# Which half of the tokens plays which role in the 2x2 products of up and gate, with four buffers for the mixed activations and a first chunk mixed half by half

### Which function is being tuned?

```python
x = _layernorm(x + attention(x, Wq, Wk, Wv, Wo))          # 8 segments of 1024 tokens, causal, window 1024
# feed-forward part, 2048 -> 8192 -> 2048
h = fwht(x * SU_ug) / SCALE
x_up   = h @ W_up.T   * (Wscale_ug[:INTER] * SCALE)
x_gate = h @ W_gate.T * (Wscale_ug[INTER:] * SCALE)
z = silu(x_gate) * x_up
z = fwht(z * SU_dp) / SCALE                                # Walsh-Hadamard transform over 8192
y = z @ W_down.T * (Wscale_dp * SCALE)
out = _layernorm(x + y)
```

### What was edited?

Three things change. The order of the four results of a unit is turned, so that token half 0 comes out in the middle and half 1 at the end; with it the halves change roles in the block product (`b11`, `b21` are now half 1; `b12`, `b22` half 0). The z buffers and their semaphores are four for two, so `take_z` waits for the spill of four results ago. And chunk 0 is mixed half by half: the first sixteen `mix64` want only half 0 and wait only for the copies of half 0, the other sixteen want half 1 and wait for its copies; the first eight of these are evicted by ScalarE and VectorE in turn, where ScalarE did all. With that the first token difference `d1` of the down product wants 24 mixes, and `d2` all 32.

```diff
         m = 6 + 2 * n
-        seq += [(m + 1, 1), (m, 1), (m + 1, 0), (m, 0)]
+        seq += [(m + 1, 0), (m, 0), (m + 1, 1), (m, 1)]
     return seq
...
 QUARTERS = [(0, 0), (1, 0), (1, 1), (0, 1)]
+QUARTERS0 = [(0, 0), (0, 1), (1, 0), (1, 1)]
...
-    if c == 0 and j < 16:
+    if c == 0 and j < 24:
         return j // 2 + 1
-    return 32 * c + j - 7
+    return 32 * c + j - 11
...
     h_t = [at(f"hact{k}", (192 + k) * KB, 512, BF16) for k in range(2)]
-    z_t = [at(f"zt{k}", (194 + k) * KB, 512, BF16) for k in range(2)]
+    z_t = [at(f"zt{k}", (194 + k) * KB, 512, BF16) for k in range(4)]
...
     pU, pZ, pG = [bank[0], bank[1]], [bank[2], bank[3]], [bank[6], bank[7]]
-    pMix = [bank[2], bank[3], bank[4], bank[5]]
+    pMix = [bank[2], bank[3]]
+    pMix0 = [bank[4], bank[5], bank[2], bank[3]]
     bX, bY, bZ = [bank[0], bank[6]], [bank[1], bank[7]], [bank[4], bank[5]]
...
     cz_out, cz_in = sem("cz_out"), sem("cz_in")
-    zd_out = [sem("zd_out0"), sem("zd_out1")]
+    zd_out = [sem(f"zd_out{k}") for k in range(4)]
     zl_in = [sem(f"zl_in{q}") for q in range(4)]
...
     x2_in = [sem(f"x2_in{k}") for k in range(4)]
-    zs_out = [sem("zs_out0"), sem("zs_out1")]
+    zs_out = [sem(f"zs_out{k}") for k in range(4)]
...
             raw = [w93[slot_of[at_n + 2 * a + b]] for a in range(2) for b in range(2)]
-            b11, b21, b22 = xm3[0][:, 0:8, :], xm3[0][:, 8:16, :], xm3[1][:, 8:16, :]
+            b11, b21, b22 = xm3[1][:, 0:8, :], xm3[1][:, 8:16, :], xm3[0][:, 8:16, :]
             for a in range(2):
...
         def mix64(c, j):
-            half, kh = QUARTERS[j // 8]
+            half, kh = (QUARTERS if c else QUARTERS0)[j // 8]
             slot = 16 * half + 8 * kh + j % 8
             if c == 0:
-                if j == 0:
+                if j in (0, 16):
                     t.wait_ge(zl0_in, 64)
-                    t.wait_ge(zs_out[0], 32 * (128 - FAR) // 2)
-                    t.wait_ge(zs_out[1], 32 * (128 - FAR) // 2)
+                    t.wait_ge(zs_out[2 * half], 32 * (128 - FAR) // 4)
+                    t.wait_ge(zs_out[2 * half + 1], 32 * (128 - FAR) // 4)
                 if j < 2:
-                    t.wait_ge(sc_z, 127 + j)
+                    t.wait_ge(ve_c12, 2 * UNITS)
                 elif j < 4:
-                    t.wait_ge(ve_c12, 2 * UNITS)
+                    t.wait_ge(sc_z, 125 + j)
                 else:
-                    of = j - 4 if j < 18 else j - 2
-                    if of < 16 and of % 2 == 1:
+                    of = j - 4 if j < 16 else j - 2
+                    if of < 24 and of % 2 == 1:
                         t.wait_ge(ve_mix, of // 2 + 1)
...
                 t.wait_ge(sc_mix, evicted(c, j - 2))
-            out = pMix[j % 4 if c == 0 and j < 16 else j % 2]
+            out = pMix0[j % 4] if c == 0 and j < 16 else pMix[j % 2]
             t.matmul(out, hadB, zs3[c % 2][:, slot, :], start=True, stop=True).then_inc(pe_h, 1)
...
             for a in range(2):
-                if du == 0:
-                    t.wait_ge(ve_mix, 8)
-                else:
+                if du >= 1:
                     t.wait_ge(ve_z12, 2 * du - 1 + a)
...
             if du == 0:
-                t.wait_ge(sc_mix, evicted(0, 23))
+                t.wait_ge(sc_mix, evicted(0, 31))
             for a in range(2):
...
                 step(10 + a)
-            if du == 0:
-                t.wait_ge(sc_mix, evicted(0, 31))
             for a in range(2):
...
             s.wait_ge(pe_z, i + 1)
-            if i >= 2:
-                s.wait_ge(zd_out[i % 2], 16 * (i // 2))
-            if i >= FAR + 2:
-                s.wait_ge(zs_out[i % 2], 32 * ((i - FAR) // 2))
-            s.copy(out=z_t[i % 2][:, :], in_=pZ[i % 2]).then_inc(sc_z, 1)
+            if i >= 4:
+                s.wait_ge(zd_out[i % 4], 16 * (i // 4))
+            if i >= FAR + 4:
+                s.wait_ge(zs_out[i % 4], 32 * ((i - FAR) // 4))
+            s.copy(out=z_t[i % 4][:, :], in_=pZ[i % 2]).then_inc(sc_z, 1)
...
                 tiles = 64 if n == 15 else FAR
-                s.wait_ge(zd_out[0], 16 * tiles // 2)
-                s.wait_ge(zd_out[1], 16 * tiles // 2)
+                for b in range(4):
+                    s.wait_ge(zd_out[b], 16 * tiles // 4)
                 for half in range(2):
...
         def evict(c, j):
-            half, kh = QUARTERS[j // 8]
+            half, kh = (QUARTERS if c else QUARTERS0)[j // 8]
             s.wait_ge(pe_h, 32 * c + j + 1)
             s.copy(out=zs3[c % 2][:, 16 * half + 8 * kh + j % 8, :],
-                   in_=pMix[j % 4 if c == 0 and j < 16 else j % 2]).then_inc(sc_mix, 1)
+                   in_=pMix0[j % 4] if c == 0 and j < 16 else pMix[j % 2]).then_inc(sc_mix, 1)
...
                 if du == 0 and at_step == 0:
-                    for j in range(16, 24):
+                    for j in range(16, 24, 2):
                         evict(0, j)
...
         def token_sums():
-            b11, b21 = xm[0][:, 0:4096], xm[0][:, 4096:8192]
-            b12, b22 = xm[1][:, 0:4096], xm[1][:, 4096:8192]
+            b11, b21 = xm[1][:, 0:4096], xm[1][:, 4096:8192]
+            b12, b22 = xm[0][:, 0:4096], xm[0][:, 4096:8192]
             t1, t2, t3, t4 = [tsum[:, 4096 * k:4096 * k + 4096] for k in range(4)]
...
             activate(i0 + 3, bY[0])
-        for j in range(1, 16, 2):
-            half, kh = QUARTERS[j // 8]
+        for j in range(1, 24, 2):
+            half, kh = QUARTERS0[j // 8]
             v.wait_ge(pe_h, j + 1)
-            v.tensor_copy(out=zs3[0][:, 16 * half + 8 * kh + j % 8, :], in_=pMix[j % 4]).then_inc(ve_mix, 1)
+            v.tensor_copy(out=zs3[0][:, 16 * half + 8 * kh + j % 8, :], in_=pMix0[j % 4] if j < 16 else pMix[j % 2]).then_inc(ve_mix, 1)
...
                 if c == 0:
-                    v.wait_ge(ve_mix, 8)
-                    v.wait_ge(sc_mix, 8)
+                    v.wait_ge(ve_mix, 12)
+                    v.wait_ge(sc_mix, evicted(0, 22))
                 else:
...
             elif which == 2:
-                v.wait_ge(sc_mix, evicted(c, 23))
+                v.wait_ge(sc_mix, evicted(c, 23 if c else 31))
                 v.wait_ge(ve_t1, c + 2)
...
                     y.dma_start(out=zs3[0][2 * m + b:2 * m + b + 1, 16 * half:16 * half + 16, :],
-                                in_=z_t[i % 2][64 * b:64 * b + 16, :]).then_inc(zs_out[i % 2], 16)
-            y.dma_start(out=dz[half, m], in_=z_t[i % 2][:, :]).then_inc(zd_out[i % 2], 16)
+                                in_=z_t[i % 4][64 * b:64 * b + 16, :]).then_inc(zs_out[i % 4], 16)
+            y.dma_start(out=dz[half, m], in_=z_t[i % 4][:, :]).then_inc(zd_out[i % 4], 16)
...
         y.wait_ge(ve_h, 128)
-        y.wait_ge(zd_out[0], 16 * 64)
-        y.wait_ge(zd_out[1], 16 * 64)
+        for b in range(4):
+            y.wait_ge(zd_out[b], 16 * 32)
         for c in range(1, 4):
```

### Where does the old version spend its time?

How to read it: one execution, slowest core, us unless ns; L and a number is a source line. 1 busy time by engine, 2 the same in 40 slices (tenths; PEclk the granted TensorE clock), 3 DMA queues, 4 the chain that set the end, 5 groups by cost and what they waited for, 6 DMA issues and landing times.

```text
span 1779.0 us, 25647 instructions; the slowest of 8 cores (1765.6 to 1779.0 us)
## 1 busy us (share of the span) xinstructions
PE 1708.7 (96%) x8456; PEld 751.1 (42%) x8456; DVE 743.8 (42%) x1028; ACT 639.0 (36%) x1043; POOL 219.8 (12%) x326
## 2 busy tenths in 40 slices
PE   5999999999999999999999999999879999999995
PEld 2333333344444444444444444444324444444443
DVE  0134334226345434344443434343354655553374
ACT  0167777655412333333333333333233223131122
POOL 4000100009450000000000000000000000001000
PEclk9999999999999999999999999999989999999998
DMA  9625560626556665566557655566535564837515
GB/s 144 98 36 93 99 107 1 190 42 119 107 126 123 113 110 95 99 115 116 98 98 155 113 109 95 99 114 112 90 108 117 95 160 78 190 59 121 116 33 196
DMA packets 84750, 190.70 MB, mean 107 GB/s; under 512 B 11024, under 2 KB 44432, under 8 KB 82864
## 3 DMA queue, kind: packets, MB, share of 16 engines
q0 software_dynamic: 39696, 128.22, 42.8%
q1 hardware_dynamic: 44640, 57.17, 11.0%
q10 hardware_dynamic: 288, 3.67, 1.0%
HBM read 280.94 MB, written 29.36 MB: 174 GB/s over the span
## 4 chain that ended last, share of the span: by engine, by line
PE 89%; DMA 5%; issue 2%; ACT 2%; DVE 1%; POOL 1%; SPq 0%; ACTq 0%; DVEq 0%; POOLq 0%
PE ps L624 54%; PE ps L450 11%; PE ps L807 6%; PE ps L615 2%; PE ps L599 2%; PE ps L463 2%; PE ps L479 2%; DMA wkv<-wkv 2%; PE ps L692 2%; PE ps L482 2%; DMA zscratch<-zt 2%; PE ps L584 2%; PE ps L498 1%; PE ps L506 1%; ACT e L861 1%
## 5 line engine op out<-in xcount | busy, mean ns | idle before, releaser
L624 PE MATMUL ps<-tsum,wsum 128*128 128x512 bf16 x1392 | 305.3, 379 | 1.5 <-ACT u L950 1.5
L624 PE MATMUL ps<-xm,wgroup 128*128 128x512 bf16 x928 | 209.8, 379 | 0.0
L624 PEld LDWEIGHTS ps<-tsum,wsum 128*128 128x128 bf16 x1392 | 136.1, 98 | 166.0 <-issue 1.9
L861 ACT ACTIVATE e<-ps 128x1024 bf16<-128x1024 f32 x192 | 148.4, 808 | 62.4 <-PE ps L463 62.4
L624 PEld LDWEIGHTS ps<-xm,wgroup 128*128 128x128 bf16 x928 | 90.7, 98 | 109.4
L1135 DVE SCALAR_TENSOR_TENSOR hact<-ps,fmisc,silu 128x512 bf16<-128x512 f32 x70 | 52.5, 750 | 184.9 <-ACT silu L922 184.2
L450 PE MATMUL ps<-xbuf,wq 128*128 128x512 bf16 x512 | 126.5, 381 | 0.0
L1182 DVE TENSOR_TENSOR p<-ps,p 128x512 f32<-128x512 f32 x58 | 40.0, 691 | 197.2 <-PE ps L624 197.2
L450 PE MATMUL ps<-att,wo 128*128 128x512 bf16 x512 | 117.6, 379 | 0.0
L913 ACT CAST zt<-ps 128x512 bf16<-128x512 f32 x128 | 74.6, 583 | 116.8 <-PE ps L584 92.5
L922 ACT ACTIVATE silu<-ps,fmisc 128x512 f32<-128x512 f32 x70 | 48.1, 687 | 166.4 <-PE ps L624 133.8
(11 more groups left out here) (157 smaller groups left out, 2232.6 us busy)
## 6 DMA issues: line engine op xcount, KB each, us to landing
wgroup<-wu POOLq DMA_DIRECT2D x64, 512.0 KB, 7.7
wgroup<-wg POOLq DMA_DIRECT2D x64, 512.0 KB, 13.0
wgroup<-wd POOLq DMA_DIRECT2D x56, 512.0 KB, 8.3
zscratch<-zt SPq DMA_DIRECT2D x128, 128.0 KB, 4.7
zset<-zscratch SPq DMA_DIRECT2D x12, 1024.0 KB, 9.0
wq<-wq POOLq DMA_DIRECT2D x16, 512.0 KB, 7.0
wo<-wo POOLq DMA_DIRECT2D x16, 512.0 KB, 10.2
r<-x SPq DMA_DIRECT2D x8, 1024.0 KB, 11.8
```

The source lines that it names most:

```text
L624: mm = t.matmul(out, weights[:, k, :], moving[:, k, :], start=(first and k == 0), stop=(k == 7), skip_group_check=True)
L861: s.activation(out=e3[n % NE][:, :, c0:512], in_=pS[:, n % 2, :, c0:512], func=AF.Exp, scale=0.125).then_inc(sc_e, 1)
```

### What were the times without the change?

| | us |
|---|---|
| median of three runs | 1784.8 |
| lowest and highest run | 1781.91, 1940.17 |
| the profiled execution, its own time | 1780.57 |
| the profiled execution, span of the slowest core | 1779.0 |
| spans of the 8 cores | 1765.6 to 1779.0 |

### What was expected?

The prediction took TensorE to bound the kernel, busy for 96% of the span. Its terms, 9.4 + 2 + 1 - 1, gave 11 to 12 us off 1784.8, so 1773 us, between 1766 and 1781.

### Faster or slower?

About level: a run takes 0.42% less time than it did.

The changed kernel took 1776.3 us (median of six runs, 1772.93 to 1777.94). In some executions one die shows a lower clock and the time is longer; those are left out of the ratios and of the times given from here on. The ratio to the kernel before is 0.9958, with a 95% interval of 0.9941 to 0.9975: it is faster by 0.42%, some 7.5 us. The profiled execution took 1776.14 us; its cores' spans are 1761.1 to 1774.6 us, where they were 1765.6 to 1779.0 us. The slowest core is core 3 now.

A forecast was written before the change was run, and what follows sets the result against it.

The forecast's parts named there:

- the wait ahead of the first mix of chunk 0: Where results end and the down product begins: TensorE's 9.4 us wait for the last z copy goes.
- 2.9 us from issue to use: Half 0's last copy, issued at 1284.56, takes 2.9 us like the last copy needed, landing before the mixes can start.
- 1 us for the loads: Ahead of the first mix: 1 us given back, since copies share the queues with the spills and four weight loads.
- 2 us of stalls in the last units: TensorE's share of ScalarE's spill waits: 1.5 us ahead of a product go, with perhaps 0.5 more beside it.
- 1 us less from evictions on two engines: Half 1 mixes of chunk 0: eight evictions, 4.67 us on ScalarE, go to two engines, so about 1 us goes.
- these copies landed by then: Half 1's last copy, issued at about 1290, should have landed when that half is wanted, at about 1295.5.
- The later d1 and d2: First down product: about in time; if they or a spill opened 15 us of gaps, about 1788 us.
- The swapped halves cost nothing: Swapped roles of the token halves in the units: same matmuls and sums in another order, no cost by themselves.

### Why was the prediction right in its direction and too high in its size?

The forecast was 11 to 12 us less, 1773 us. The change brought 0.42%, some 7.5 us (ratio 0.9958, interval 0.9941 to 0.9975), and 1776.3 us. The place and the direction were right. Three terms of the sum were mis-sized, all towards too much; in the profiles they come to 5.7 us in place of 11.4.

**The main cause of the gain** is the wait ahead of the first mix of chunk 0, as forecast. From the last mix_h to that mix it was 9.9 us in the mean of the cores and is 3.0 us, so 6.8 us went. It takes both parts of the change. With the mixing half by half but two z buffers the kernel came to 0.9979 of the time before: the first mix came as early, but the fourth waited 1.9 to 3.8 us for ScalarE, since it needs a PSUM bank that ScalarE empties only when a z buffer is free. With four z buffers alone the time stayed at 0.9997 (0.9987 to 1.0007), and the first mix still started 9.6 us after the last mix_h. Then the last copy is issued 1.2 us after the last mix_h in place of 6.9, but lands at almost the same moment, because it now runs beside four weight loads of 512 KB. Taking the result early was worth nothing until the mixes could begin with the other half.

**First missed step: "2.9 us from issue to use" for the copy of half 0.** The forecast had this copy landed before the mixes could start. That figure was read from the last copy of the kernel before, issued at 1295.73, when three of the four weight loads had landed and the last had 1.8 us to go. The copy that counts is issued at 1283.50 on the slowest core, amid them, and takes 6.9 us to land. The forecast allowed 1 us for the loads; TensorE still waits 2.6 us for the copy in the mean of the cores (1.8 to 3.9). So 6.8 us went where 8.4 were forecast. With those loads held until the first mix, the copy landed in 2.1 us and the mix followed 0.44 us after the last mix_h; with the spills put behind the copies instead, it still took 6.2 us. So it is the weight loads, and hardly the queue's own spills. The copies are issued by SyncE and the loads by GpSimd, so they do not share an issuing queue, as the forecast had it. The Trainium skill, in "DMA: Bandwidth & Descriptors", section "Issuing engines are not separate DMA queues", says that transfers started from different engines run on the same 16 DMA engines and interleave; the trace agrees, with 2.1 us for the copy alone and 6.9 us beside the loads. The kernel before already showed it, in the DMA view of its slowest core, issues from 1284 to 1286 us, for the very copy that the forecast named (issued at 1284.56):

```profile
zset<-zt SPq DMA_DIRECT2D x2, 16.0 KB, 6.7
```

**Second missed step: 2 us of stalls in the last units, counted as gone.** 1.3 us did go: from the first mix_h to that of result 123 (results are numbered in their order, 127 is the last) it is 784.1 us in place of 785.4. But 1.7 us came back right behind: 0.7 us more up to the mix_h of 124 and 1.0 us more in the pair of products after it. There TensorE waits for VectorE, whose weight sums for the first down unit stand ahead of the last unit's additions and want weights that land late. The forecast did not count this wait, though the kernel before had it. Its slowest core:

```profile
1269.59 1.23 DVE L1160 TENSOR_TENSOR wsum<-wgroup 128x2048 bf16<-128x2048 bf16 x1 [10.54 <-DMA wgroup<-wd]
...
1277.66 0.38 PE L584 MATMUL ps<-hact,cst 128*128 128x512 bf16 x1 [2.67 <-DVE hact L1135]
...
1277.88 5.30 PE L624 MATMUL ps<-tsum,wgroup 128*128 128x512 bf16 x16
```

The wait right ahead of the mix_h of 124 was 1.8 us in the mean of the cores and is 2.6 us. On six of eight cores, where it was one before, the sixteen matmuls behind it then took about 5.4 us from mix_h to mix_h in place of 3.7, and the granted clock of the stretch from 1275 to 1285 us was 0.83 on the slowest core. With only these sums moved behind the two middle results, the mix_h of 124 came 14.03 us after that of 123 on all cores (16.8 in the mean with the change), the next one 3.67 us later, and the kernel took 1770.58 us. So a wait that the change left in place took back what the four buffers had freed; with four buffers alone, too, 1.3 us went and 1.1 came back. Why the wait is longer is not shown. The last of the four loads is issued 2.96 us ahead of the mix_h of 123 on every core of both kernels, so a stall that goes ahead of it moves the loads as well; it took 10.7 us to land in the mean before and 11.4 after, and 11.2 with two buffers and the rest of the change, which is within the spread of the cores (9.7 to 12.8).

**Third missed step: 1 us less from evictions on two engines.** The interval from the first down product to the first product of d1 grew by 0.9 us, from 9.8 to 10.7, where 1 us less was forecast. Some 0.5 us of it is a wait for the copies of half 1 at the seventeenth mix, on four cores (0.6, 1.0, 0.7 and 2.1 us); the forecast had these copies landed by then. The rest is the pace: with one bank for each engine, VectorE's evictions follow each other every 1.32 us, 0.69 us of work and 0.63 us of waiting for the next mix, so 0.66 us a mix, and ScalarE alone makes one every 0.58 us. With ScalarE alone the interval was 9.84 to 10.23 us on cores without the wait, against 9.98 to 10.37; that points the same way but is too small to call settled. The first mixes up to the product are 0.2 us shorter.

By the means of the cores: -6.8 for the first mix, -1.3 + 0.7 + 1.0 in the last units, +0.9 - 0.2 in the mixes, together -5.7 us. The forecast had -8.4, -2 and -1. The cores' spans differ by 6.0 us in the mean; the rest of the 7.5 us is not placed, and it is within the interval of the ratio. The later d1 and d2, the forecast's way to a slower kernel, opened no gap: from d1 to d4 it is 13.8 us before and after. The swapped halves cost nothing, as forecast: from the first mix_h to that of result 123 it is 784.1 us with them and 784.2 with four buffers in the old order.

### What carries over to other kernels?

The time a small transfer takes must be read at the moment when the change will issue it, among the transfers that run then, and not from the quietest one of its kind. What a stall taken away is worth also depends on the waits that stay behind it: look for them in the trace before, here VectorE's wait for weights ahead of the additions, and for the clock at which TensorE goes on after them. And when a buffer is doubled, look for what else the late step holds, here a PSUM bank that the next stage writes.

### What did the runs show of the hardware beside that?

After the wait of TensorE in the last unit the next sixteen matmuls took either 3.7 us, at the full granted clock (2.4 GHz), or 5.0 to 5.4 us, for the most part at the lower one (1.2 GHz). Seven of the kernels here have this wait, so there are 56 cores to compare. After the 23 waits of up to 1.97 us the clock was the full one, and after the 21 of 2.57 us or more it was the lower one. Of the twelve between, eight were followed by the lower clock (1.98, 2.03 and 2.19 us among them) and four by the full one: 2.48 and 2.54 us with two buffers, 2.29 and 2.46 us with four. What decides there stays open. In the kernels with four z buffers five or six of eight cores went on at the lower clock, in those with two, one and two of eight; the waits were longer in the mean with four (2.6 us in the changed kernel, 1.8 in the kernel before). In the kernel with the weight sums moved, which has no wait there, all eight cores stayed at the full clock.

The first sixteen mixes and the way to the first product take less when they follow mix_h at once (5.2 to 5.3 on seven of eight cores) than after a wait of 1.8 us or more for the copies (5.9 to 6.7).
